# Edge sums of layer 0 over both column halves of TensorE, in a graph network of five layers

**Trace summary.** One profiled execution on the slowest core, in us unless ns is written; L12 is line 12 of the kernel. 1 busy time (PEld: TensorE's weight loads), 2 busy tenths in 40 slices (PEclk: granted clock), 3 DMA queues, 4 the chain that ended last, 5 costly groups with the idle time before them and its releaser, 6 DMA issues.

```text
span 4374.7 us, 78111 instructions
## 1 busy us (share of the span) xinstructions
PE 4139.7 (95%) x29527; PEld 2076.5 (47%) x29528; DVE 2188.5 (50%) x5162; ACT 1261.0 (29%) x1979; POOL 2772.5 (63%) x2739
## 2 busy tenths in 40 slices
PE   1499999999999999999999999999999999999998
PEld 0244444444444455555545554544555555555554
DVE  5588888888888322222225555553233232333434
ACT  1677777777777300000001111110000000000000
POOL 0376666666666067777747676755777774777774
PEclk9799999999999999999999999999999999999999
DMA  4466666666666777777787777787777779777675
GB/s 58 115 200 211 213 212 206 207 207 213 208 212 215 220 222 216 214 214 215 218 238 212 209 212 210 209 230 215 214 214 211 224 215 255 205 203 205 203 210 151
DMA packets 1001672, 900.99 MB, mean 206 GB/s; under 512 B 271620, under 2 KB 945456, under 8 KB 1001201
## 3 DMA queue, kind: packets, MB, share of 16 engines
q1 hardware_dynamic: 870544, 741.36, 56.4%
q0 software_dynamic: 74880, 115.33, 10.3%
q10 hardware_dynamic: 55874, 39.22, 3.2%
HBM read 742.55 MB, written 153.10 MB: 205 GB/s over the span
## 4 chain that ended last, share of the span: by engine, by line
PE 77%; POOL 8%; DVE 5%; issue 5%; DMA 3%; ACT 1%; SPq 1%; ACTq 0%; DVEq 0%; POOLq 0%
PE dense_sum L1716 21%; PE pair L1716 14%; PE dense_sum L1747 12%; PE pair L1707 8%; PE pair L1747 8%; POOL row_parts L675 7%; PE window L1540 2%; PE window L1546 2%; PE conv L1628 2%; DVE work L1422 1%; PE conv L1631 1%; PE pair L1546 1%; PE pair L1628 1%; PE window L1551 1%; DMA counts<-matrix 1%
## 5 line engine op out<-in xcount | busy, mean ns | idle before, releaser
L1716 PE MATMUL dense_sum<-counts,parts 128*128 128x448 fp8e4 x5880 | 1377.9, 354 | 9.0 <-DMA counts<-matrix 6.3
L675 POOL DMA_INDIRECT row_parts<-table_a,index_held x928 | 967.2, 1042 | 497.0 <-issue 291.5
L675 POOL DMA_INDIRECT row_parts<-table_b,index_held x928 | 966.4, 1041 | 475.8 <-issue 368.2
L926 ACT CAST counts<-pair 128x784 fp8e4<-128x784 f32 x1120 | 882.9, 814 | 270.8 <-PE pair L1707 244.3
L1716 PEld LDWEIGHTS dense_sum<-counts,parts 128*128 128x128 bf16 x5880 | 554.5, 98 | 547.2 <-issue 101.3
L1716 PE MATMUL pair<-counts,parts 128*128 128x448 fp8e4 x3920 | 790.7, 353 | 0.0
L1422 DVE TENSOR_SCALAR work<-iota_x,work 128x392 bf16<-128x392 f16 x2240 | 643.4, 340 | 152.5 <-PE pair L1707 149.7
L1707 PE MATMUL pair<-work 128*128 128x392 bf16 x2240 | 655.3, 335 | 28.0 <-ACT counts L926 14.7
L1747 PE MATMUL dense_sum<-counts,parts 128*64 128x448 fp8e4 x5880 | 663.2, 358 | 0.0
L724 POOL DMA_INDIRECT row_parts<-table_x,index_held x464 | 526.0, 1134 | 126.9 <-issue 124.2
L1716 PEld LDWEIGHTS pair<-counts,parts 128*128 128x128 bf16 x3920 | 363.3, 98 | 406.3 <-issue 92.3
(11 more groups left out here) (201 smaller groups left out, 2840.4 us busy)
## 6 DMA issues: line engine op xcount, KB each, us to landing
counts<-matrix SPq DMA_DIRECT2D x700, 784.0 KB
matrix<-counts SPq DMA_DIRECT2D x140, 784.0 KB, 3.9
row_parts<-table_a,index_held POOLq DMA_INDIRECT x928
row_parts<-table_b,index_held POOLq DMA_INDIRECT x928
work<-deg_dram ACTq DMA_DIRECT2D x56, 224.0 KB
work<-dinv_dram ACTq DMA_DIRECT2D x56, 224.0 KB
edge_in<-in_edge_attr_dram SPq DMA_DIRECT2D x195, 64.0 KB
table_a<-turned_parts SPq DMA_DIRECT2D x56, 168.0 KB
```

Source lines behind the costliest of these rows:

```text
L675: pool.indirect_dma_start(out=row_parts[:, k, j, :], out_offset=None, in_=tables[layer], in_offset=bass.IndirectOffsetOnAxis(ap=of_tile(j) ...
L926: act.copy(to[:, :, :, i, :], pair_bank[number % 2][:, :, 0:COLUMNS].rearrange("p i (b c) -> p i b c", c=SPAN), saturate=False).then_inc(S ...
L1716: pe.matmul(dense_of(layer, batch), parts[:, c * CHUNK + i, 0:2 * D], counts_of(slot, i), start=first, stop=False)
```

**Starting point.**

| what | value |
|---|---|
| median of three runs | 4378.96 us |
| the profiled execution | 4376.55 us, span 4374.7 us |
| TensorE (PE) busy, whole span | 4139.7 us (95%) |
| VectorE (DVE) busy, whole span | 2188.5 us (50%) |
| PE busy, 400 to 1000 us (layer 0) | 587.25 of 600 us |
| DVE busy, 400 to 1000 us | 507.97 of 600 us |
| ScalarE (ACT) busy, 400 to 1000 us | 444.54 of 600 us |
| DVE busy, 1700 to 4374 us (behind layer 0) | 966.04 of 2674 us |

**Computes.**

```python
def conv(h, W, b):                      # W is split into rows for h[dst], h[src], edge_attr
    m = jnp.concatenate([h[dst], h[src], edge_attr], axis=1) @ W + b
    return jax.ops.segment_sum(m, dst, num_segments=n_nodes)
h = jax.nn.relu(conv(x, W1, b1)); h = jax.nn.relu(conv(h, W2, b2)); out = conv(h, W3, b3)
```

**Patch.** In layer 0, the edge tiles 0, 2, 4, 6 of a group go to the lower 64 columns of TensorE, and tiles 1, 3, 5, 7 to the upper 64. Each half adds up in its own 64 partitions of the same bank. DVE adds both halves to `edge_resid`, one after the other; the second waits for all adds before it. The number of adds of a unit rises from 1 to 2, or from 3 to 4 for a loose one.

```diff
-    ADDS_AFTER = list(itertools.accumulate(1 if i is None else 3 for _, _, i in UNITS))
+    ADDS_AFTER = list(itertools.accumulate(2 if i is None else 4 for _, _, i in UNITS))
...
-            def add_edges(bank, at, done, column=0):
+            def add_edges(bank, at, done, column=0, half=0):
                 to = edge_resid[0:WIDE, bass.ds(at, WINDOW)]
-                dve.tensor_tensor(to, bank[0:WIDE, column:column + WINDOW], to, ALU.add).then_inc(done, 1)
+                of = bank[half * D:half * D + WIDE, column:column + WINDOW]
+                dve.tensor_tensor(to, of, to, ALU.add).then_inc(done, 1)
...
-                if UNITS[u][2] is None:
-                    add_edges(window[0], at, S["added"], 2 * WINDOW)
-                else:
-                    add_edges(window[0], at, S["added"], WINDOW)
+                column = (2 if UNITS[u][2] is None else 1) * WINDOW
+                add_edges(window[0], at, S["added"], column)
+                if UNITS[u][2] is not None:
                     add_rows(window[0], at, S["added"], held + 1)
+                reach(dve, S["added"], ADDS_AFTER[u] - 1)
+                add_edges(window[0], at, S["added"], column, 1)
...
+            def edge_sums_halves(bank, k, hot, column):
+                for j in range(TILES):
+                    half = slice((j % 2) * D, (j % 2 + 1) * D)
+                    ins = pe.matmul(bank[half, column:column + WINDOW], edge_bits[:, k, j * WIDE:j * WIDE + D],
+                                    tile_of(hot, j), start=j < 2, stop=j >= TILES - 2)
+                return ins
...
-                        edge_sums(window[0], u % 2, onehot_of(u % 2), 2 * WINDOW).then_inc(S["summed"], 1)
+                        edge_sums_halves(window[0], u % 2, onehot_of(u % 2), 2 * WINDOW).then_inc(S["summed"], 1)
...
-                        edge_sums(window[0], k, onehot_of(k), WINDOW).then_inc(S["summed"], 1)
+                        edge_sums_halves(window[0], k, onehot_of(k), WINDOW).then_inc(S["summed"], 1)
```

**After the run.** New time over old: 1.0038, so close to no change.

The kernel after took 4396.79 us, the median of six runs (4392.61 to 4402.21), against 4381.99 us for six runs of the one before. The ratio is 1.0038 with a 95% interval of 1.0025 to 1.005: slower by some 17 us by the ratio, and by 14.8 us between the medians. The forecast was 26 us faster.

The account below looks back on a forecast made before the run. The prediction took TensorE to set the pace where the change acts, PE being busy 587 of 600 us. It summed 4379 - 46 (shorter loads) + 20 (DVE's adds behind loose units) = 4353 us, 4332 to 4373 in 8 cases of 10.

Parts of the forecast that it names:

- The neighbours overlap, and TensorE saves 46 us: Edge-sum loads on alternating column halves: 32 ns each, not 61; about 0.23 us a unit, 46 us over 196 units.
- 196 adds of 0.50 us, mostly into idle time: One more dependent DVE add per unit, 0.50 us each: 98 us of DVE work, mostly falling into its idle time.
- Behind a loose unit at most 29 us, I count 20: Third four bins ready 1.0 us later in 58 positions: at most 29 us, counted as 20, ScalarE's pace catching part.
- the cap of 0.5 us: Behind a loose unit: third four bins, ready 1.0 us later at about 826.7, hold PE for up to 0.5 us.
- Netting a gain against a loss measured elsewhere: The forecast's sum over the kernel: 46 us of TensorE gain subtracted, 20 us of DVE loss added, giving 4353 us.
- The strongest way to the other side, DVE emptying the ring in the ordinary positions: 0.25 us in 140 other positions, with the 29 us, costs 64 us against 46: 4397 us; chance of slower 0.08.

Follow-up runs that it names:

- TensorE's part alone: Against the kernel before: edge sums on both column halves, DVE adds only the lower half, once a unit; 4358.68 us, ratio 0.9935.

**Why the prediction was wrong.**

A position is one step of layer 0: one unit (the edge sum of a group, which DVE then adds to `edge_resid`) and 16 bin products on TensorE, for which DVE writes one row each. In 58 positions a loose unit follows, a second group whose sums DVE adds in the position behind, just ahead of that position's own unit. These adds stand in front of the rows of the ninth to twelfth bin product. "The stretch" is the time from the first to the last edge product; the change made it 21 us longer.

The main cause: the added DVE work falls, in 116 of 196 cases, into the positions behind a loose unit, in which DVE adds two units in a row ahead of bin rows that TensorE takes next. There DVE sets the pace: in all 54 such positions that were measured, the ninth bin product waited for its row and started 0.147 us after it, and TensorE's idle time before these products rose from 0.2 to 25.3 us. Most of TensorE's gain is waited away. With the second adds in these places alone, the others left out, the kernel was 0.5% slower than before; with them only in the 80 other places it was 0.5% faster.

- **"The neighbours overlap, and TensorE saves 46 us": right on TensorE, wrong for the span.** The average step from load to load fell from 61.4 to 33.5 ns, 44 us in all. With TensorE's part alone, and one add a unit on DVE, the stretch from the first to the last edge product fell by 26 us only (1268.7 to 1242.4). The forecast took all of the saving as time because TensorE was busy 587 of 600 us. The 18 us that are missing lie nearly all at the bin products: in that kernel TensorE stood idle before them for 39.6 us in the stretch and not 27.4, and their own busy time grew from 641.2 to 646.1 us. Of the 12.2 us, DVE's rows account for 2.5 and ScalarE's evictions for 3 to 6; what the rest waited for stays open.
- **"196 adds of 0.50 us, mostly into idle time": half right.** The 0.50 us between dependent adds was read where one unit ends and the next begins; inside a unit they follow each other after 0.30 to 0.33 us. Idle time did take up the second adds that do not follow a loose unit: as the only second adds, these 80 made the stretch 5.7 us longer than none did.
- **"Behind a loose unit at most 29 us, I count 20": the step that failed.** The place was right, the size was not, and it was added to a gain that it destroys. On top of TensorE's part alone, all second adds cost 47 us (1242.4 to 1289.8). Of this the positions behind a loose unit hold 57 x 0.66 us = 38 us: 8.60 us with TensorE's part alone, 9.26 us with the change. In the position whose timeline the forecast used, the ninth product, the first behind the adds, came 0.70 us late, above the cap of 0.5 us. Two terms of the cap were off. It put the rows 1.0 us later; against the first bin product they began 0.88 us later, 0.66 us for the two adds and 0.23 us because the first add began later. And it took the first row at the mean of 0.34 us and nothing from the row to the product, where the trace before shows 0.52 us for that row and the trace after 0.147 us more until the product starts.
- **Netting a gain against a loss measured elsewhere.** Second adds alone, with TensorE's sums as before, cost 31 us of the stretch; the sums on two halves alone gained 26; both together cost 21, and not 5. So beside the adds only 10 of the 26 us of gain were left. Where two engines take turns as the one waited for, terms of a sum are not independent.
- **The strongest way to the other side, DVE emptying the ring in the ordinary positions, did not happen.** Of the positions neither with nor behind a loose unit, the mean went from 8.32 to 8.26 us. The loss came from the crowded positions, each behind a loose unit. That way was put at 4397 us, and 4396.79 us were measured; the agreement is luck, since its terms (35 us in the ordinary positions, the whole 46 us as gain) did not come.
- **The mean hid it.** DVE was busy 85% of the 600 us from 400 to 1000 us before and 88% after. From 150 to 1450 us its bin rows still waited 103.9 us for TensorE to free their slots after the change (148.8 before), so on average it had room. The idle time lies in front of the adds, where all slots are full, and the need behind them. DVE's longest waits, before and after:

```profile
DVE work L1422 <- PE pair L1707: 148.8, 145, 4.7
```

```profile
DVE work L1424 <- PE pair L1716: 103.9, 113, 2.7
```

The Trainium skill, TensorEngine Tiling (Array Packing), says under Theoretical Speedup that a 64-wide stationary side allows up to twofold; the loads here came to 61.4 / 33.5 = 1.83. Under PSUM Bottleneck it says that tiling speeds up TensorE but not the evacuation of PSUM, and that after a fourfold speedup the copy out of PSUM may become the limit. No run here has a fourfold speedup, but the trace agrees in direction at 1.83: each edge sum now leaves two pieces to add, and all second adds on top of TensorE's part alone made the stretch 47 us longer.

**What to carry to other kernels.**

Splitting an accumulation over column halves speeds up TensorE but leaves two partial sums, so look up first what the engine that adds them does next, position by position: a mean busy share of 85% says nothing of the crowded ones. Do not subtract a loss from a gain when both lie in the same stretch; where the other engine is waited for, most of the gain is gone as well (here 10 of 26 us were left). In this kernel the place of the adds was worth 17 us of the stretch: with the same second adds put behind the next rows, the kernel took 4377.9 us, about even with the one before (ratio 0.998, 0.9971 to 0.999; the stretch in its trace was 4 us longer than before).

**What was not expected of the hardware.**

DVE's rows are not of one length: in a position behind a loose unit of the kernel after, the first of four took 0.49 us and later ones 0.30 us. GpSimd was running its own pass over the edge parts until 842.73 us, so the first row falls under that pass and the later ones mostly not. Over the whole trace of that kernel the first rows that ran beside such a pass for over 0.1 us took 0.45 us on average (153 of them), the other first rows 0.32 us; in the kernel before it was 0.48 and 0.32 us. GpSimd's second pass changed too: its mean from 400 to 1600 us was 704 ns before, 829 ns with the change, and 897 ns with the second adds only where units meet. But it does not follow the number of adds: with all second adds put behind the next rows it was 657 ns, and with TensorE's part alone 667 ns. Its line in the kernels before and after:

```profile
L715 POOL TENSOR_TENSOR edge_held<-edge_held 128x128 f32<-128x128 f32 x158 | 111.2, 704 | 12.4
```

```profile
L715 POOL TENSOR_TENSOR edge_held<-edge_held 128x128 f32<-128x128 f32 x159 | 131.9, 829 | 12.5
```

That the two engines slow each other here is argued from these times alone and not shown; no run changed one without the other.
